# A first attention step written out by hand, with a changed order of loads, projections and statistics

### What does this kernel compute?

```python
q = layernorm(x) @ Wq
k, v = split(ctx @ Wkv)
q, k = rope(q, pos), rope(k, pos)
attn = softmax(q @ k.T / sqrt(8)) @ v
x = x + tanh(g_xattn) * (attn @ Wout + bout)
h = layernorm(x)
w = router_weights(h, Wr, temperature)
gate = h @ Wg; up = h @ Wu
gate[:2] += h @ Ga @ Gb; up[:2] += h @ Ua @ Ub
mid = silu(gate) * up
out = mid @ Wd; out[:2] += mid[:2] @ Da @ Db
x = x + tanh(g_ffn) * sum_e(w[e] * out[e])
```

### Which lines change?

Step 0 is taken out of the loop on PE, ACT and POOL and written out as `first_step`; on DVE its operations join the list ahead of the loop. The k and q projections of pair 2 (batches 4 and 5) now lie inside it, with k first, while pairs 0 and 1 are projected ahead. The transposes of pair 2 move from between the first logits of batch 0 into that step. On DVE the rotary turn of q of pair 1 goes ahead of the first row maxima. The statistics of batches 6 to 15 stay one part with one inverse root, but their `bn_stats` are spread over three places, and the inverse root is taken inside the first step. The loads of the later x, of the last ctx and of the small constants are issued before the first spread of q. Half of the low part of Wq goes from DVE to POOL. In the other steps `attend(b, 2)` goes ahead of the second half of the q projection. The diff, cut to its core:

```diff
-        KBANK = [TBANK] * 2 + [HBANK] * (PAIRS - 2)
+        KBANK = [TBANK] * 3 + [HBANK] * (PAIRS - 3)
...
             sp.dma_start(GATE[:, 1:2], g_ffn.partition_broadcast(P)).then_inc(d_gate, 16)
             sp.dma_start(TEMP[:], temperature.partition_broadcast(P)).then_inc(d_gate, 16)
+            load_x(3)
+            load_ctx(2)
+            load_x(4)
+            sp.dma_start(BOUT[:], bout.partition_broadcast(P)).then_inc(d_late, 16)
+            sp.dma_start(TRI[:], lower_tri).then_inc(d_late, 16)
+            sp.dma_start(RW[:], Wr.rearrange("(k p) e -> p k e", p=P)).then_inc(d_late, 16)
...
             spread_q(0)
-            load_x(3)
-            load_ctx(2)
-            sp.dma_start(BOUT[:], bout.partition_broadcast(P)).then_inc(d_late, 16)
-            sp.dma_start(TRI[:], lower_tri).then_inc(d_late, 16)
-            sp.dma_start(RW[:], Wr.rearrange("(k p) e -> p k e", p=P)).then_inc(d_late, 16)
-            load_x(4)
-            step(-1)
+            spread_max(0, 0)
+            spread_k(1)
+            spread_q(1)
+            spread_max(0, 1)
...
+            def q_weights(k):
+
+                s = slice(D * k, D * (k + 1))
+                for n in range(2):
+                    pool.wait_ge(wq_hi, 2 * k + n + 1)
+                    nc.gpsimd.tensor_tensor(ordered(PWL[:, 0, s], n), columns(PW[:, 0, s], n),
+                                            ordered(PWH[:, 0, s].bitcast(F32), n), ALU.subtract).then_inc(wq_lo0, 1)
+
             pool.wait_ge(consts, 3)
             rstd1_of(0)
             c_low(0)
             k_weights()
+            q_weights(0)
             rstd1_of(1)
             c_low(1)
-            rotate(pool, nc.gpsimd, 0, KW, KR, k_terms, k_turn, k_rot)
-            low16(pool, nc.gpsimd, 0, KR, K16, k_hi, k_lo, k_dma)
-            rstd1_of(2)
             pool.wait_ge(wv_hi, 1)
             nc.gpsimd.tensor_tensor(PWL[:, 1, D:], PW[:, 1, D:], PWH[:, 1, D:].bitcast(F32),
                                     ALU.subtract).then_inc(wv_lo, 1)
+            rotate(pool, nc.gpsimd, 0, KW, KR, k_terms, k_turn, k_rot)
+            low16(pool, nc.gpsimd, 0, KR, K16, k_hi, k_lo, k_dma)
+            c_low(2)
             rotate(pool, nc.gpsimd, 1, KW, KR, k_terms, k_turn, k_rot)
+            rstd1_of(2)
+            rotate(pool, nc.gpsimd, 1, QW, QR, q_terms, q_turn, q_rot)
             low16(pool, nc.gpsimd, 1, KR, K16, k_hi, k_lo, k_dma)
-            rotate(pool, nc.gpsimd, 1, QW, QR, q_terms, q_turn, q_rot)
             low16(pool, nc.gpsimd, 1, QR, Q16, q_hi, q_lo, q_dma)
-            rstd1_of(3)
+
+            def first_step():
+                rotate(pool, nc.gpsimd, 2, KW, KR, k_terms, k_turn, k_rot)
+                rstd1_of(3)
+                low_third(0, 0)
+                low16(pool, nc.gpsimd, 2, KR, K16, k_hi, k_lo, k_dma)
+                pool.wait_ge(wo_hi, 1)
+                nc.gpsimd.tensor_tensor(PWL[:, 2, :], PW[:, 2, :], PWH[:, 2, :].bitcast(F32),
+                                        ALU.subtract).then_inc(wo_lo, 1)
+                pool.wait_ge(tanh_done, 1)
+                nc.gpsimd.tensor_scalar(TGB[:], BOUT[:], TG2[:, 0:1], None, ALU.mult).then_inc(tgb_done, 1)
+                pool.wait_ge(tgb_done, 1)
+                add_bias(0)
 
             def step(i):
...
-            for i in range(B):
+            first_step()
+            for i in range(1, B):
                 step(i)
...
+            def split_third(k):
+                act.wait_ge(d_ws[k // 3], 16)
+                c = slice(512 * (k % 3), 512 * (k % 3 + 1))
+                nc.scalar.activation(WH[:, k // 3, c], WS[:, k // 3, c], ACT.Copy).then_inc(wh_done, 1)
+
+            def first_step():
+                exps(0, 0)
+                m_evac(0, 1)
+                norm1(4)
+                norm1(5)
+                exps(0, 1)
+                act.wait_ge(d_pw[2], 16)
+                nc.scalar.activation(PWH[:, 2, :], PW[:, 2, :], ACT.Copy).then_inc(wo_hi, 1)
+                hT_high(2)
+                exps(0, 2)
+                m_evac(1, 0)
+                high16(2, KR, K16, k_rot, k_hi, k_dma)
+                exps(0, 3)
+                v_evac(1)
+                m_evac(1, 1)
+                norm1(6)
+                norm1(7)
+                split_third(0)
 
...
             table(1)
+            hT_high(1)
             high16(0, KR, K16, k_rot, k_hi, k_dma)
             high16(0, QR, Q16, q_rot, q_hi, q_dma)
-            hT_high(1)
+            c_high(2)
             spread_k(0)
-            act.wait_ge(d_pw[2], 16)
-            nc.scalar.activation(PWH[:, 2, :], PW[:, 2, :], ACT.Copy).then_inc(wo_hi, 1)
             table(2)
-            norm1(4)
-            norm1(5)
             table(3)
+            act.wait_ge(d_gate, 48)
+            nc.scalar.activation(TG2[:], GATE[:], ACT.Tanh).then_inc(tanh_done, 1)
             high16(1, KR, K16, k_rot, k_hi, k_dma)
             table(4)
+            m_evac(0, 0)
             table(5)
-            m_evac(0, 0)
+            high16(1, QR, Q16, q_rot, q_hi, q_dma)
+            table(6)
             v_evac(0)
-            table(6)
-            high16(1, QR, Q16, q_rot, q_hi, q_dma)
             table(7)
-            m_evac(0, 1)
-            act.wait_ge(d_gate, 48)
-            nc.scalar.activation(TG2[:], GATE[:], ACT.Tanh).then_inc(tanh_done, 1)
-            act.wait_ge(d_late, 48)
-            nc.scalar.activation(RWH, RW[:], ACT.Copy).then_inc(rw_hi, 1)
-            hT_high(2)
-            norm1(6)
-            for i in range(B):
+            first_step()
+            for i in range(1, B):
                 step(i)
 
...
+            def stats1_in(m):
+                stats1_of(2 * m)
+                stats1_of(2 * m + 1)
...
-            def stats1_in(batches):
-                for b in batches:
-                    stats1_of(b)
-
             clear_v()
-            stats1_in((0, 1))
+            stats1_in(0)
             guess1_of(0)
             find_angles(True)
             shift1(0)
             find_angles(False)
             spread_trig()
-            q_weights(0)
+            stats1_in(1)
+            guess1_of(1)
             hT_low(0)
             q_weights(1)
-            stats1_in((2, 3))
-            guess1_of(1)
+            shift1(1)
+            stats1_in(2)
+            guess1_of(2)
             rope(0, KBANK[0], k_ps, KR, KW, k_lo, k_terms)
-            shift1(1)
             rope(0, HBANK, q_ps, QR, QW, q_lo, q_terms)
             rotate(dve, nc.vector, 0, QW, QR, q_terms, q_turn, q_rot)
-            stats1_in((4, 5))
+            hT_low(1)
             low16(dve, nc.vector, 0, QR, Q16, q_hi, q_lo, q_dma)
-            guess1_of(2)
-            hT_low(1)
             rope(1, KBANK[1], k_ps, KR, KW, k_lo, k_terms)
-            shift1(2)
+            rope(1, HBANK, q_ps, QR, QW, q_lo, q_terms)
+            stats1_in(3)
             row_max(0, 0)
             row_max(0, 1)
-            rope(1, HBANK, q_ps, QR, QW, q_lo, q_terms)
             row_max(0, 2)
-            stats1_in((6, 7, 8, 9))
+            stats1_in(4)
             row_max(0, 3)
-            stats1_in((10, 11, 12, 13, 14, 15))
+            shift1(2)
+            row_max(1, 0)
+            rope(2, KBANK[2], k_ps, KR, KW, k_lo, k_terms)
+            row_max(1, 1)
+            stats1_in(5)
+            stats1_in(6)
+            stats1_in(7)
             guess1_of(3)
-            row_max(1, 0)
+            row_max(1, 2)
             hT_low(2)
+            row_max(1, 3)
             shift1(3)
+            row_max(2, 0)
             rope(2, HBANK, q_ps, QR, QW, q_lo, q_terms)
-            for i in range(B):
+            for i in range(1, B):
                 step(i)
 
...
-                elif m >= 2:
+                elif m == 3:
                     pe.wait_ge(q_terms, 2 * (m + 1))
+                elif m == 2:
+                    pe.wait_ge(mT_sb, 2)
...
-                elif b:
+                elif b >= 2:
                     pe.wait_ge(mT_sb, 2 * b)
                 else:
-                    pe.wait_ge(k_terms, 4)
-                    pe.wait_ge(d_const, 16 * 2)
+                    pe.wait_ge(k_terms, 2 * (b + 2))
+                    pe.wait_ge(d_id16, 16)
...
+                attend(b, 2)
                 if q_pair(i) is not None:
                     project_q(q_pair(i), 1)
-                attend(b, 2)
...
+            def first_step():
+                logits_t(0, 0)
+                transpose_m(0, 1)
+                logits(1, 0)
+                logits_t(0, 1)
+                attend(0, 0)
+                project_k(2)
+                logits(1, 1)
+                transpose_h(2)
+                logits_t(0, 2)
+                attend(0, 1)
+                transpose_m(1, 0)
+                logits(1, 2)
+                project_v(1)
+                logits_t(0, 3)
+                attend(0, 2)
+                project_q(2, 0)
+                logits(1, 3)
+                project_q(2, 1)
+                transpose_m(1, 1)
```

(63 more changed lines are left out.)

### What does the profiler show before the change?

How to read it: one execution, slowest core, us unless ns; L and a number is a source line. 1 busy time by engine, 2 the same in 40 slices (tenths; PEclk the granted TensorE clock), 3 DMA queues, 4 the chain that set the end, 5 groups by cost and what they waited for, 6 DMA issues and landing times.

```text
span 473.4 us, 11325 instructions
## 1 busy us (share of the span) xinstructions
PE 440.7 (93%) x4376; PEld 361.4 (76%) x4376; DVE 299.5 (63%) x567; ACT 216.6 (46%) x375; POOL 206.8 (44%) x226
## 2 busy tenths in 40 slices
PE   1775899999999999998999999999999999999997
PEld 0664676777776666776889888888988888898886
DVE  6847669999999987345656545464544546464555
ACT  3534658778777776482523232223223222322321
POOL 5552748867767645196435051070070280360000
PEclk9978669999999999999999999999999999999999
DMA  7164111211201220003001002001010000000022
GB/s 190 46 193 157 47 35 38 69 35 40 70 15 60 70 70 3 2 9 124 3 1 66 1 0 68 0 1 66 1 53 13 0 0 0 1 1 0 1 88 91
DMA packets 18452, 20.48 MB, mean 43 GB/s; under 512 B 5096, under 2 KB 17128, under 8 KB 18408
## 3 DMA queue, kind: packets, MB, share of 16 engines
q1 hardware_dynamic: 15912, 19.45, 12.4%
q10 hardware_dynamic: 2496, 0.41, 0.5%
HBM read 11.30 MB, written 2.10 MB: 28 GB/s over the span
## 4 chain that ended last, share of the span: by engine, by line
PE 75%; DVE 13%; issue 5%; POOL 4%; DMA 1%; SPq 1%; ACT 0%; DVEq 0%; POOLq 0%
PE PS L1247 61%; DVE MX L961 6%; PE PS L1373 4%; PE PS L1331 3%; PE PS L1357 2%; PE PS L1275 1%; DMA ID<-in_ident 1%; DVE X L985 1%; PE PS L1390 1%; DVE ST L992 1%; DVE SM L953 1%; DVE SM L956 1%; PE PS L1260 1%; PE PS L1384 1%; POOL H L423 1%
## 5 line engine op out<-in xcount | busy, mean ns | idle before, releaser
L1139 DVE TENSOR_TENSOR SM<-SM,PS 128x512 f32<-128x512 f32 x64 | 43.8, 687 | 107.0 <-PE PS L1247 65.5
L801 ACT ACTIVATE SM<-PS 128x512 f32<-128x512 f32 x64 | 38.2, 599 | 140.5 <-PE PS L1247 140.5
L1247 PE MATMUL PS<-H2H,WH 128*128 128x512 f32 x256 | 100.5, 392 | 0.0
L1247 PE MATMUL PS<-H2L,WH 128*128 128x512 f32 x256 | 100.0, 391 | 0.0
L1247 PE MATMUL PS<-H2H,WL 128*128 128x512 f32 x256 | 99.9, 390 | 0.0
L961 DVE TENSOR_REDUCE MX<-PS 128x8 f16<-128x1024 f32 x64 | 77.6, 1213 | 22.7 <-PE PS L1331 22.6
L669 ACT ACTIVATE E<-PS 128x1024 f32<-128x1024 f32 x64 | 65.5, 1023 | 31.4 <-PE PS L1357 30.2
L1247 PE MATMUL PS<-WH,MH 128*128 128x256 f32 x256 | 71.7, 280 | 0.7 <-DVE LG L1017 0.7
L1247 PE MATMUL PS<-WL,MH 128*128 128x256 f32 x256 | 71.6, 280 | 0.0
L1247 PE MATMUL PS<-WH,ML 128*128 128x256 f32 x256 | 71.4, 279 | 0.0
L448 POOL TENSOR_SCALAR WH<-WS 128x512 fp32r<-128x512 f32 x18 | 26.8, 1491 | 70.3 <-PE PS L1247 69.7
(11 more groups left out here) (169 smaller groups left out, 698.7 us busy)
## 6 DMA issues: line engine op xcount, KB each, us to landing
WS<-in_Wexp SPq DMA_DIRECT2D x8, 768.0 KB, 4.5
QK<-Q SPq DMA_DIRECT2D x24, 128.0 KB, 2.1
QK<-K SPq DMA_DIRECT2D x21, 128.0 KB, 2.1
out<-X SPq DMA_DIRECT2D x8, 256.0 KB, 2.2
X<-in_x SPq DMA_DIRECT2D x3, 512.0 KB, 6.1
CTX<-in_ctxT SPq DMA_DIRECT2D x1, 768.0 KB, 5.2
X<-in_x SPq DMA_DIRECT2D x2, 256.0 KB, 4.0
QK<-MT SPq DMA_DIRECT2D x32, 4.0 KB
```

What stands on the lines that cost most here:

```text
L801: nc.scalar.activation(SIL[:, c, :], PS[:, c, :], ACT.Silu).then_inc(silu_done, 1)
L1139: nc.vector.tensor_tensor(MID[:, c, :], SIL[:, c, :], PS[:, 2 + c, :], ALU.mult).then_inc(m_done, 1)
L1247: last = mm(dst, s, m, start=n == 0, stop=n == len(ops) - 1)
```

### How fast was the old version?

| | before |
|---|---|
| time, median of 3 runs | 472.34 us |
| all runs | 473.37, 469.19, 472.34 us |
| the profiled execution: time | 475.17 us |
| its span | 473.4 us |
| PE busy | 440.7 us (93%) |
| DVE busy | 299.5 us (63%) |
| ACT busy | 216.6 us (46%) |
| POOL busy | 206.8 us (44%) |
| DMA rate, first five of 40 equal slices | 190, 46, 193, 157, 47 GB/s |

### Faster or slower?

Run time went down by 1.6%.

| | before | changed |
|---|---|---|
| time, median | 472.59 us (4 runs) | 464.19 us (4 runs) |
| all runs | 469.19 to 473.37 us | 462.94, 464.15, 464.23, 467.07 us |
| ratio to before, 95% interval | | 0.984 [0.980, 0.988] |
| the profiled execution: time, span | 475.17, 473.4 us | 462.94, 461.1 us |
| its mean granted clock | 0.971 | 0.985 |

The kernel became 8.4 us faster by the medians, and between 5.7 and 9.4 us faster by the interval. The two profiled executions lie 12.3 us apart in span, which is more than that: the one of before was a long one at a low mean clock. So the traces serve to find places, and the sizes are taken from runs.

A forecast was written before the change was run, and what follows sets the result against it. Between 20 and 60 us, PE and DVE waiting for each other was taken as the bound, all else as PE-bound. Waits 6.7 - 1.5 plus clock 3.8 gave 9.0 us, so 472.3 - 9.0 = 463.3 us, range 456 to 471 us.

The forecast's parts named there:

- The wait for the rotary turn: PE before the transposes of pair 2, behind q's turn and two row maxima: 2.66 us claimed to go.
- The wait for the statistics: PE before the q projection of pair 2, behind six DVE statistics: 4.02 us claimed to go, 1.5 us given back.
- The clock: Step 1, mostly at the low level: without PE's 4 us rest, 3.8 of 5.5 us were claimed to return.
- The loads: Bulk loads moved into the second slice, so the spreads should meet fewer of them; counted as nothing.
- The other side: First step bound by DVE and short hand-overs, low clock a step longer: near 477 us; slower by over 1%, chance 0.08.

The follow-up runs named there:

- run 43: A count, not a numbered run: the kernel before, unchanged, was timed 43 times beside the experiments; mean 471.55 us at a mean clock of 0.980.
- the split wait: Kernel before, with the first transposes and tables waiting for the float32 identity alone, no longer for the float16 one: 470.18 us beside 471.07 us, ratio 0.9967.

### Why was the prediction right in its sum, and not in its steps?

The prediction was 463.3 us and the measured median is 464.19 us. The main cause of the gain is the new order of work ahead of and in the first step, and in it above all the rotary turn of q of pair 1 on DVE, which now goes ahead of the first row maxima: moved alone in the old kernel it took the time from 472.28 to 468.30 us (3.1 us at equal clock). Here "at equal clock" compares runs of two kernels whose mean granted clock agrees within 0.001; the old kernel was run 43 times for this. The whole new order, with the loads and the first wait left as they were and nothing ahead of the first logits waiting for a late load, measured 466.09 us beside 472.55 us, 4.7 us at equal clock. Step 0 is the first step of the loop, step 1 the next.

**The wait for the rotary turn (2.66 us).** Right. PE stood 2.66 us before the transposes of pair 2; in the changed trace they wait for nothing, and the moved turn alone brought 3.1 us. The time saved is kept to the end: the trace with the moved turn alone is 7.8 us ahead of the old one at the start of step 2 (61.95 beside 69.80 us) and still 7.8 us when the long run of expert products begins (218.96 beside 226.78 us). Part of this lead is the clock of the two executions, 0.985 and 0.971.

**The wait for the statistics (4.02 us, of which 1.5 were to be given back, so 2.5 net).** Too large. The wait is that of PE ahead of the q projection of pair 2, behind DVE's statistics of x. The last six of them, of batches 10 to 15, were only a part of it: taken over 8 of the 256 columns in the old kernel, they left 2.86 of the 4.02 us, and the time fell by 1.2 us at equal clock. In the changed kernel they still stand ahead of the operand of the q projection, and the wait shrank to 2.47 us, by 1.55 us. Of the order's 4.7 us, 3.1 are the moved turn, and the traces put 1.3 into the later steps, which the prediction did not count. That leaves about 0.3 us, within the spread of the runs, for all the rest: the 1.55 us here, a third wait of PE (ahead of the q projection of pair 1, 2.79 us before and 0.71 us now), and against them the waits that the new order brings, such as 1.53 us for the spread of q ahead of the first logits. How these share it was not tested. With the same six statistics cut short the changed kernel took 462.09 us and kept only 0.32 us of the wait, so at most 2.1 us are left there.

**The clock (3.8 us).** This step failed, in two ways. The prediction held that with a shorter rest of PE the clock would stay up in step 1, which took 13.86 us against 8.31 us for step 2. In the changed trace step 1 takes 13.99 us, and the low level is met there just the same (a granted clock of 0.62 beside 0.60). With the wait nearly taken away, by the cut statistics (0.32 us), step 1 still took 13.76 us, while in the old order, with the full 4.02 us, it took 9.76 us at a granted clock of 1.00 in two traces (the moved turn alone; the earlier loads with the split wait). So this rest does not decide the level in step 1. The other fault is the size: step 1 holds transposes and a q projection that step 2 lacks, so it does not fall to 8.31 us at full clock but to 9.76 us, and at most 4.1 of the 5.5 us were clock. The mean granted clock over whole runs did not rise either: 0.980 in the mean of the 43 old runs (0.975 to 0.989) and 0.981 in that of the four changed ones (0.974 to 0.985).

What the runs showed in its place is that how long PE stays at the low level differs from run to run of one program, and that 0.014 of mean clock, from 0.989 to 0.975, costs the old kernel 472.93 - 469.01 = 3.9 us. The medians of before and after differ by 8.4 us, but runs of equal clock by 6.5 us; the 1.9 us between may be such luck, and the few runs do not settle it. What lets the level fall where it does stays open.

The Trainium skill (TensorE: Matmul & The Clock Gate, Part 1: The HAM clock gate) says that how many matmuls run slow at a kernel's start varies between runs of the same kernel. The runs here show such a variation for the whole execution, 0.975 to 0.989 over 43 runs of one program; as the old kernel's trace has a granted clock of 0.83 between 20 and 50 us and of 0.57 between 50 and 70 us, what varies here need not be the start. The same page of the Trainium skill (Terms) puts the penalty at the throttled time times one minus the clock ratio, half of it at these two levels. Here 0.014 of a span of 470 us stands for 0.014 x 470 / 0.5 = 13.2 us more at the low level, and the cost was 3.9 us where that rule gives an estimate of 6.6 us. Step 1 of the old kernel shows the same: a clock of 0.60 over 13.86 us stands for 11.1 us at the low level, and it cost 13.86 - 9.76 = 4.1 us where the rule gives 5.5. Part of the difference is that PE has rests in this step at full clock, busy 9.34 of 9.76 us with the moved turn alone, which the slower matmuls fill (13.86 of 13.86 us); the rest is not explained.

**What was left out: the head and the later steps.** The prediction gave the head of the program nothing. But the first transposes and tables waited for a semaphore shared by two identity matrices, of which only the float16 one, not needed there, was late: PE's first work stood until 10.59 us on that load. The change gave each its own semaphore, and this alone brought 2.0 us at equal clock (470.18 beside 471.07 us by the medians). It gave nothing to the later steps either, where `attend(b, 2)` now goes ahead of the second half of the q projection; the traces show steps 3, 5, 7 and 9 shorter by some 0.3 us each (step 3 takes 9.51 instead of 9.84 us), 1.3 us together, which no run tested alone. So 4.7 us of order, the later steps included, and 2.0 us of head make the 6.5 us at equal clock, within their spread.

**The loads.** To give them nothing was right by themselves: ahead of the first spread in the old order, and with the split wait, they measured 470.43 us, ratio 0.9972, no more than the split wait alone. But the new order needs them. It rounds the ctx of pair 2, which comes with the last ctx load, ahead of the first spread of k, and with late loads it took 473.72 us, slower than before, until that rounding was moved behind the spread (466.09 us).

**The other side (477 us).** A first step bound by hand-overs that keeps the clock low a step longer did not come: step 2 takes 8.31 us in both traces.

That the sum came out close is luck. Two terms brought little or nothing (3.8 us of clock, and most of the 2.5 us for the statistics), and their place was taken by what was missed (2.0 us of head, 1.3 us of later steps) and by the clock that the runs happened to have (1.9 us).

### What carries over to other kernels?

Where engines hand over to each other in a chain, look for the operation that only stands in the wrong place of an in-order list: moving two DVE operations of 1.4 us in sum ahead of two row maxima gave 3.1 us, while moving all late loads alone gave nothing that the runs could tell. A semaphore shared by two loads makes the early user wait for the late load; give each its own. When an earlier use and an earlier load come in one change, undo them one by one with care: the load alone brought nothing, and the use without the load cost 5.8 us at equal clock (473.72 against 466.09 us by the medians). Before a step is called slow, it is to be compared with one that holds the same work: beside step 2 (8.31 us) step 1 (13.86 us) seemed to lose 5.5 us to the clock, and at full clock it takes 9.76 us.

### What was not expected of the hardware?

The mean granted clock of one and the same program differed from 0.975 to 0.989 between timed runs, and its time with it by 3.9 us, nearly half of the effect to be measured. The profiled execution of the kernel before had 0.971, below all 43 timed runs, so the two traces differ by 12.3 us of span where runs of equal clock differ by 6.5. In the trace of the changed kernel with short statistics the clock fell to the low level at about 37 us, where the rests of PE in the 9 us before were at most 0.77 us, so no single long wait is needed for it here. And with a rest of 4.02 us left as it was, step 1 ran at full clock in two traces.
